# Graph layer with experts on one core: two buffers of gated rows, and 18 tiles' rows stored in DRAM and added after the node passes

### What is the reference?

```python
xn = _layernorm(x)                                          # 6250 rows of 256
x = x + gnn(xn, src, dst, edge_weight) + mix(xn)            # 106,250 edges; linear attention
xt = _layernorm(x)
top_p, top_idx = top_k(softmax(xt @ Wr + br), 2)
weights = top_p / top_p.sum(-1, keepdims=True)
y_e = gelu((xt_ln * ln_g[e] + ln_b[e]) @ W1[e] + b1[e]) @ W2[e] + b2[e]    # 8 experts, hidden 1024
out = x + sum over a token's two experts of weight * y_e[token]
```

### What was edited?

There are two `yg` buffers and two `tokn` buffers, used in turn; the copy of the tokens moves from VectorE to ScalarE. Tiles 0 to 17 are no longer added in their passes: SyncE stores their gated rows in a table in DRAM (`ytab`), reads them back into 12 buffers of SBUF (`back`), six of them during the last nodes and the others later, and GpSimd adds them to `out` then, in the order of `TAIL`: tiles 0 to 5 between the last slot scatters, tiles 6 to 17 after slot scatter 48 and ahead of tiles 37 to 55. The 17 tiles 18 to 34 are added in their passes as before. In passes with no add the slot scatters stand between the gather halves, not inside the first half. The pad rows are written once `s_bases` is given, no longer after the whole list.

```diff
+NSTORE = 18
+ADD0 = 48
+TAIL = ([("slots", 45), ("tile", 0), ("tile", 1), ("tile", 35), ("slots", 46), ("tile", 2), ("tile", 3), ("tile", 36), ("slots", 47),
+         ("tile", 4), ("tile", 5), ("slots", 48)] + [("tile", j) for j in range(6, NSTORE)])
...
-    yg = xin[:, :, :].rearrange("p b d -> p (b d)").bitcast(F32)[:, 0:2 * D].rearrange("p (a d) -> p a d", a=2)
+    yg = [xin[:, 2 * b:2 * b + 2, :].rearrange("p b d -> p (b d)").bitcast(F32).rearrange("p (a d) -> p a d", a=2) for b in range(2)]
...
+    out_order = list(range(NSTORE, EIT - TLAG)) + [t for what, t in TAIL if what == "tile"] + list(range(NKEEP, PAIRS))
+    order = {j: at for at, j in enumerate(out_order)}
...
+        def y_store(j, b):
+            sp.wait_ge(s_yg, j + 2)
+            sp.dma_start(ytab[bass.ds(j * 2 * P, 2 * P), :].rearrange("(a p) d -> p a d", p=P), yg[b]).then_inc(s_ys, 16)
+        def y_back(j):
+            if j == 0:
+                sp.wait_ge(s_ys, 32 + 16 * NSTORE)
+            if j == 5:
+                sp.wait_ge(s_idx, 2 * EIT + 2)
+            if j == 6:
+                sp.wait_ge(s_sT, NT)
+            if j >= NBACK:
+                sp.wait_ge(s_add, ADD0 + 32 * order[j - NBACK] + 32)
+            sp.dma_start(back[j % NBACK], ytab[j * 2 * P:(j + 1) * 2 * P, :].rearrange("(a p) d -> p a d", p=P)).then_inc(s_yb[j % NBACK], 16)
...
-        with sp.Fori(SEL0 + 2, FULL - 1) as n:
+        with sp.Fori(0, NSTORE // 2) as k:
+            for b in range(2):
+                n = 2 * k + SEL0 + 2 + b
+                node(n, s=n - SEL0, j=n - (SEL0 + 1), store=b)
+        with sp.Fori(SEL0 + 2 + NSTORE, FULL - 2) as n:
             node(n, s=n - SEL0, j=n - (SEL0 + 1))
+        n = FULL - 2
+        node(n, s=n - SEL0, j=n - SEL0 - 1)
+        for j in range(6):
+            y_back(j)
...
-        sp.wait_ge(s_list, 1)
-        e = tile_w1(NSEL, 1)
+        sp.wait_ge(s_bases, 1)
         for k in range(NEXP):
             r = sp.value_load(basei[0:1, k:k + 1], min_val=0, max_val=ZROW)
             sp.dma_start(slots[bass.ds(r, 2 * P), :].rearrange("(a p) d -> p a d", p=P), padrow[:, :, :]).then_inc(s_pads, 16)
+        sp.wait_ge(s_list, 1)
+        e = tile_w1(NSEL, 1)
...
         tile_rows(NSEL + 2, 1)
+        for j in range(6, NBACK):
+            y_back(j)
         for k in range(NPOST):
...
+            for j in range(NBACK + 2 * k, min(NBACK + 2 * k + 2, NSTORE)):
+                y_back(j)
...
-        def tile_out(j, source, tok=None):
-            pool.wait_ge(s_yg, j + 2)
-            if tok is None:
-                tok = toki[:, j, :]
+        def tile_out(j, source, tok, position, back_=False):
+            if back_:
+                pool.wait_ge(s_yb[j % NBACK], YB0[j % NBACK] + 16 * (j // NBACK) + 16)
             else:
-                pool.wait_ge(s_tok, j + 1)
+                pool.wait_ge(s_yg, j + 2)
...
-            pool.wait_ge(s_add, 32 * j + 16)
+            pool.wait_ge(s_add, 32 * position + ADD0)
...
-        with pool.Fori(CTX_IT + 3, TLAG) as i:
-            gathers(i, 0, lambda: scatters(i - (CTX_IT + 3)))
+        with pool.Fori(CTX_IT + 3, TLAG + NSTORE) as i:
+            gathers(i, 0)
+            scatters(i - (CTX_IT + 3))
             gathers(i, 1)
-        with pool.Fori(TLAG, EIT) as i:
-            gathers(i, 0, lambda: scatters(i - (CTX_IT + 3)))
-            tile_out(i - TLAG, yg, tokn)
-            gathers(i, 1)
+        with pool.Fori(0, (EIT - TLAG - NSTORE) // 2) as k:
+            for b in range(2):
+                i = 2 * k + TLAG + NSTORE + b
+                gathers(i, 0, lambda: scatters(i - (CTX_IT + 3)))
+                tile_out(i - TLAG, yg[b], tokn[b], i - TLAG - NSTORE)
+                gathers(i, 1)
+        i = EIT - 1
+        gathers(i, 0, lambda: scatters(i - (CTX_IT + 3)))
+        tile_late(i - TLAG)
+        gathers(i, 1)
+        for what, t in TAIL:
+            if what == "slots":
+                scatters(t)
+            else:
+                tile_late(t)
         for j in range(NKEEP, PAIRS):
-            tile_out(j, late[j - NKEEP])
+            tile_late(j)
...
-            if not (isinstance(j, int) and j >= NKEEP):
-                act.wait_ge(s_add, 32 * j + 16)
+                if stored:
+                    act.wait_ge(s_ys, 16 * j + 16)
+                else:
+                    act.wait_ge(s_ys, 16 * NSTORE + 32)
+                    act.wait_ge(s_add, 32 * (j - NSTORE) + ADD0 - 32)
+                    act.activation(tok, toki[:, bass.ds(j, 1), :].rearrange("p a b -> p (a b)"), ACT.Copy)
...
-        def tokens_next(j):
-            dve.wait_ge(s_add, 32 * j + 16)
-            dve.tensor_copy(tokn[:, :], toki[:, bass.ds(j, 1), :].rearrange("p a b -> p (a b)")).then_inc(s_tok, 1)
```

More of the change, by code:

```diff
@@ L62, in program @@
     slots = nc.dram_tensor("slots", (NEXP * CAP + 2 * P, ROW), F32, kind="Internal").ap()
+    ytab = nc.dram_tensor("y_table", ((NSTORE + 1) * 2 * P, D), F32, kind="Internal").ap()
     wtab1 = nc.dram_tensor("w1_table", (NEXP * P, 2 * W1N), F16, kind="Internal").ap()
@@ L65, in program @@
     with ExitStack() as part:
-        whole(nc, part, xn_table, xn16_table, slots, wtab1, wtab2, x, src, dst, edge_weight, gnn_W1, gnn_b1,
+        whole(nc, part, xn_table, xn16_table, slots, ytab, wtab1, wtab2, x, src, dst, edge_weight, gnn_W1, gnn_b1,
               gnn_W2, gnn_b2, Wqkv, Wout, gamma, Wr, br, ln_g, ln_b, ffn_W1, ffn_b1, ffn_W2, ffn_b2, out)
@@ L84, in __call__, with whole @@
         self.settle()
-def whole(nc, part, xn_table, xn16_table, slots, wtab1, wtab2, x, src, dst, edge_weight, gnn_W1, gnn_b1,
+def whole(nc, part, xn_table, xn16_table, slots, ytab, wtab1, wtab2, x, src, dst, edge_weight, gnn_W1, gnn_b1,
           gnn_W2, gnn_b2, Wqkv, Wout, gamma, Wr, br, ln_g, ln_b, ffn_W1, ffn_b1, ffn_W2, ffn_b2, out):
@@ L235, in whole @@
     bT = dabT[:, 576:592].rearrange("p (c e) -> p c e", c=KC)
-    tokn = dabT[:, 432:434].bitcast(I32)
+    tokn = [dabT[:, 432 + 2 * b:434 + 2 * b].bitcast(I32) for b in range(2)]
     cur = sb("cur", [P, NEXP])
@@ L258, in whole @@
     late += [view.bitcast(F32).rearrange("p (a d) -> p a d", a=2)
-             for view in (xin[:, 2:4, :].rearrange("p b d -> p (b d)"), hot[0][:, :, :, :].rearrange("p k t w -> p (k t w)"),
+             for view in (xin[:, 0:2, :].rearrange("p b d -> p (b d)"), hot[0][:, :, :, :].rearrange("p k t w -> p (k t w)"),
                           hot[1][:, :, :, :].rearrange("p k t w -> p (k t w)"))]
+    back = [view.rearrange("p (a d) -> p a d", a=2)
+            for view in (wkv[:, 0, :, :].rearrange("p c n -> p (c n)").bitcast(F32),
+                         wkv[:, 1, :, :].rearrange("p c n -> p (c n)").bitcast(F32),
+                         ek[:, :, :].rearrange("p a d -> p (a d)"),
+                         xT[:, :, :, :, :].rearrange("p h a c n -> p (h a c n)").bitcast(F32),
+                         v[:, :, :, :].rearrange("p h c n -> p (h c n)")[:, 0:2 * D], srcT[:, 0:2 * D])]
+    back += [acc_flat[:, 9216 + k * 2 * D:9216 + (k + 1) * 2 * D].rearrange("p (a d) -> p a d", a=2) for k in range(6)]
+    NBACK = len(back)
     psE = [banks[0], banks[1]]
@@ L355, in whole @@
     s_gr = sem("s_gr")
-    s_front, s_back, s_router = sem("s_front"), sem("s_back"), sem("s_router")
+    s_front, s_rear, s_router = sem("s_front"), sem("s_rear"), sem("s_router")
     s_lnT, s_lnc = sem("s_lnT"), sem("s_lnc")
@@ L364, in whole @@
     s_xe, s_b2 = ([sem(f"s_{n}{h}") for h in range(2)] for n in ("tile_rows", "tile_b2"))
-    s_add, s_tok = sem("s_added"), sem("s_tokens_next")
+    s_add, s_ys = sem("s_added"), sem("s_ystored")
+    s_bases = sem("s_bases")
+    s_yb = s_x + s_cl + s_tab[1:2]
+    YB0 = [16] * 7 + [16 * -(-(NT - b) // XB) for b in range(XB)] + [32 * 4]
+    assert len(s_yb) == len(YB0) == NBACK
     s_Yh = sem("s_tile_Yhalf")
@@ L369, in whole @@
     s_list, s_pads, s_lc = sem("s_list"), sem("s_pads"), sem("s_lc")
+    out_order = list(range(NSTORE, EIT - TLAG)) + [t for what, t in TAIL if what == "tile"] + list(range(NKEEP, PAIRS))
+    order = {j: at for at, j in enumerate(out_order)}
+    assert len(order) == PAIRS
     def not_first(j):
@@ L417, in _ @@
         expert_load(0)
+        for k in range(2):
+            sp.dma_start(ytab[(2 * NSTORE + k) * P:(2 * NSTORE + k + 1) * P, :], zeros[:, 0:D]).then_inc(s_ys, 16)
         sp.dma_start(out[N:N + P, :], zeros[:, 0:D]).then_inc(s_out, 16)
@@ L494, in expert_store, with node @@
                 expert_load(e + 1)
-        def node(n, s=None, j=None, e=None):
+        def node(n, s=None, j=None, e=None, store=None):
             last = isinstance(n, int) and n == FULL
@@ L509, in node @@
                 tile_w2(j)
+            if store is not None:
+                y_store(j - 1, store)
             if e is not None:
@@ L599, in _ @@
             pool.dma_start(slots[NEXP * CAP + k * P:NEXP * CAP + (k + 1) * P, :], padrow[:, k, :]).then_inc(s_sc[k], 16)
```

(52 more changed lines are left out.)

### Where does the old version spend its time?

How to read it: one execution, slowest core, us unless ns; L and a number is a source line. 1 busy time by engine, 2 the same in 40 slices (tenths; PEclk the granted TensorE clock), 3 DMA queues, 4 the chain that set the end, 5 groups by cost and what they waited for, 6 DMA issues and landing times. The chain is left out here.

```text
span 1867.5 us, 43728 instructions
## 1 busy us (share of the span) xinstructions
PE 1445.0 (77%) x13365; PEld 1208.3 (65%) x13365; DVE 1244.5 (67%) x4130; ACT 804.7 (43%) x1694; POOL 1169.4 (63%) x1078
## 2 busy tenths in 40 slices
PE   2449967777787878778787787877778778859996
PEld 1226746666676667667676666766667667647995
DVE  6965556777786668666786767866668666644442
ACT  1424423433344445444454444544445444535663
POOL 1435677777767777777777777777777776121232
PEclk9969976767678888787797877977888787889998
DMA  6654437778566576565765657656576666467884
GB/s 215 207 169 142 141 106 255 253 251 289 190 201 200 171 212 189 176 201 170 211 196 170 207 166 207 191 174 199 170 211 189 174 205 168 125 180 232 259 251 122
DMA packets 167867, 361.51 MB, mean 194 GB/s; under 512 B 25648, under 2 KB 119274, under 8 KB 151430
## 3 DMA queue, kind: packets, MB, share of 16 engines
q1 hardware_dynamic: 102772, 220.81, 36.0%
q0 software_dynamic: 61296, 137.20, 27.1%
q10 hardware_dynamic: 3746, 2.83, 0.5%
HBM read 294.42 MB, written 66.32 MB: 193 GB/s over the span
## 5 line engine op out<-in xcount | busy, mean ns | idle before, releaser
L630 POOL DMA_INDIRECT got<-xn_table,idx x832 | 854.1, 1027 | 334.5 <-issue 234.9
L1512 PE MATMUL bank<-arena,stage 128*128 128x256 f16 x1968 | 290.0, 306 | 0.3 <-ACT arena L793 0.3
L1512 PEld LDWEIGHTS bank<-arena,stage 128*128 128x128 f16 x1968 | 220.0, 113 | 61.0 <-issue 11.2
L1512 PE MATMUL bank<-stage,arena 128*128 128x256 f16 x1968 | 223.4, 274 | 7.0 <-DMA stage<-w_table 7.0
L1512 PE MATMUL bank<-hot,got 128*128 128x64 f16 x4992 | 185.7, 198 | 43.6 <-DMA got<-xn_table,idx 38.1
L1512 PEld LDWEIGHTS bank<-hot,got 128*128 128x128 f16 x4992 | 176.6, 102 | 59.1 <-DMA got<-xn_table,idx 44.5
L1512 PEld LDWEIGHTS bank<-stage,arena 128*128 128x128 f16 x1968 | 190.9, 98 | 29.9 <-issue 7.2
L641 POOL DMA_INDIRECT slots<-row,slot x98 | 103.3, 1054 | 102.2 <-DVEq L1295 78.8
L793 ACT ACTIVATE arena<-bank,dabT 128x256 f32<-128x256 f32 x328 | 133.6, 472 | 56.5 <-PE bank L1512 55.8
L660 POOL DMA_INDIRECT out_dram<-xin,dabT x76 | 123.8, 1629 | 44.3 <-issue 22.2
L1104 DVE TENSOR_TENSOR hot<-mask,wT 128x512 f16<-128x512 f16 x210 | 144.1, 690 | 1.0
(11 more groups left out here) (287 smaller groups left out, 3020.1 us busy)
## 6 DMA issues: line engine op xcount, KB each, us to landing
stage<-w_table SPq DMA_DIRECT2D x96, 1024.0 KB, 6.8
stage<-in_L_ffn_W_dram SPq DMA_DIRECT2D x16, 1024.0 KB, 11.6
w_table<-arena SPq DMA_DIRECT2D x16, 1024.0 KB
arena<-w_table SPq DMA_DIRECT2D x16, 1024.0 KB, 5.7
arena<-slots SPq DMA_DIRECT2D x56, 260.0 KB, 3.4
got<-xn_table,idx POOLq DMA_INDIRECT x832
arena<-in_L_ffn_b_dram SPq DMA_DIRECT2D x56, 128.0 KB, 6.1
acc<-in_x_dram SPq DMA_DIRECT2D x6, 1024.0 KB, 16.0
```

The costliest lines, as they stand in the source:

```text
L630: pool.indirect_dma_start(out=got[h][:, k, :], out_offset=None, in_=xn16_table[:, :], in_offset=bass.IndirectOffsetOnAxis(ap=idx[h][:, k:k ...
L1512: return pe.matmul(o, lhsT, rhs, start=start, stop=stop, **kw)
```

### How long did it take before?

| what | value |
|---|---|
| median of three runs | 1868.8 us (1866.31 to 1871.85) |
| the profiled execution: time, span | 1869.27 us, 1867.5 us |
| mean granted clock of TensorE | 0.825 |
| busy share PE / PEld / DVE / ACT / POOL | 77% / 65% / 67% / 43% / 63% |
| 760 to 1000 us: PE / DVE / POOL busy of 240 us | 194.01 / 173.16 / 178.54 us |
| 1580 to 1868 us: PE / DVE / POOL busy of 288 us | 240.44 / 133.78 / 71.72 us |
| 1580 to 1868 us: granted clock, DMA share | 0.91, 0.66 |

### What was predicted before the run?

It took GpSimd to set the pace in expert-tile passes, the node chain to limit the saving there, and GpSimd's serial adds to end the tail: 1869 - 62 + 76 = 1883 us, range 1843 to 1922.

### What happened to the run time?

The kernel now needs 1.3% more time.

The changed kernel took 1892.8 us, the median of four runs (1888.15 to 1895.76), against 1867.6 us for the kernel before (1865.94 to 1871.85): a ratio of 1.0126, 95% interval 1.0103 to 1.0148. That is slower, clear of the noise, and by less than 2%. The forecast was 1883 us.

What follows compares the result with a forecast made beforehand.

Steps and rivals of the forecast that it cites:

- the passes would gain 62 us: Passes with an expert tile: 48 us from 18 stored passes plus 14 us from the 17 others.
- the tail would lose 76: Tail: GpSimd's serial adds replace TensorE as its end, and the last three nodes lose some us; plus 76 us.
- The adds would pile up in the tail and end the kernel: Tail: after tile 6, 31 tiles follow in order, ending at 1903 to 1934 against 1861 before.
- 7.5 us a tile: Tail: mixed time per tile's adds, between 6.5 us undisturbed and 11.2 us beside weight loads; 31 tiles end at 1934.
- the 11.2 us case: Tail: the longest time of a tile's adds beside weight loads, against 6.5 us undisturbed.
- 1700 was forecast: Tail: tile 6 can be added only after its read, issued after the load at 1684.36, so about 1700, old clock.
- The 18 stored passes would save 2.7 us each, 48 us, bounded by the node chain: Stored passes: adds cost 3.9 us a pass, but the node chain limits the saving to about 2.7 us, 48 us in all.
- The pair of copies 26.5 us apart: Before the first add, two node tiles stood 26.5 us apart, taken as the node chain's limit on passes without adds.
- The second buffer would give 0.8 us in each of 17 passes, 14 us: Passes with adds: second buffer and the wait leaving VectorE take perhaps 0.8 us from each of 17, 14 us.
- only 28.5 and 25.7 us: Expert-tile passes: GpSimd's waits for VectorE in 900 us; its busy and issue times were said to fill nearly all.
- The last three node tiles would lose some us: Last three nodes: slot scatters 46 and 47 stand behind adds whose rows must first be read back; some us lost.
- The strongest way to a faster kernel: Adds run at 6.5 us throughout, tail costs 42 us, passes gain 65: 1846 us; faster overall had chance 0.29.

### Why was the forecast right, and which terms were off?

The forecast added two terms: the passes would gain 62 us, and the tail would lose 76. The direction and the mechanism of the loss were right. That the sum came within 10 us of the measured time was luck: the passes gained 87.7 us (49.1 + 38.6), 26 more than forecast, and the tail lost 105 us, 29 more. The two misses nearly cancel. The start and the first ten node tiles lost another 7.7 us that wasn't in the sum.

**The main cause of the slower time is GpSimd's queue of adds at the end.** Each tile's add waits until the one before has landed, since two tiles can hold the same token. Deferring tiles 6 to 17 to the end made that a queue of 31 tiles that begins late. TensorE's last product came 67 us earlier than before (1784.1 against 1851.5 us), and the kernel ended 108.6 us behind it instead of 16.0. With those twelve adds left out, and nothing else, the kernel took 1798.6 us instead of 1892.8. With the reads back left out as well it took 1801.1 us, so the reads aren't it.

**The adds would pile up in the tail and end the kernel: right.** The tail was forecast at plus 76 us and came to plus 105 (12.0 - 4.4 + 5.1 + 92.6). The mis-sized term is the time of one add: 7.5 us a tile was taken as a mean over 31, and it was 8.6, 11.2 us for the 13 beside weight loads and 6.6 us for the rest. The 7.5 would have needed only some 7 tiles at 11.2 us (7 x 11.2 + 24 x 6.5 = 234). In the trace before, GpSimd mostly waited for ScalarE's rows in the tail, and for a landed add in the 11.2 us case; with adds issued whenever the last one lands, it was the rule there. What the sum left out is that TensorE works off a tile every 11.0 us in that stretch (164.7 / 15). At 11.2 us an add, GpSimd can't catch up while the weights are loaded, so the twelve extra tiles wait until the loads end, and 15 tiles were still to be added when TensorE was done. The start was well placed: tile 6 was added at 1624 us, which is 1692 on the time axis of the trace before (node tile 48 came 68 us earlier), and 1700 was forecast.

The Trainium skill, page "DMA: Bandwidth & Descriptors", section "Rules for kernel authors", says that an accumulating DMA reads its destination and writes it later with nothing holding the bytes in between, so that the earlier DMA's semaphore must be waited for. By that rule the serial queue can't be had cheaper by dropping the wait. No run here shows what happens without the wait.

The Trainium skill has, on the same page, section "Anatomy of one DMA — SWDGE (gpsimd) path", a fit for a DMA issued from GpSimd, about 2.0 us plus bytes over 436e3, which gives an estimate of 2.3 us for 128 KB. The trace doesn't bear that out for these adds: GpSimd waited 3.0 to 3.4 us after the second issue in all but the last of the quiet turns, and 7.1 to 9.9 us in most tiles beside the weight loads; the measurement decides.

**The 18 stored passes would save 2.7 us each, 48 us, bounded by the node chain: right.** They saved 49.1 us. From 600 to 1500 us GpSimd waited 42.7 us for VectorE's indices, nearly all of it in these passes (1.2 us fell into 1100 to 1480 us), so it wasn't GpSimd that set the pace in them. The pair of copies 26.5 us apart was a fair sample of what the chain does without an add. The deferral gives this by itself: with one buffer and the deferral these passes took 26.2 us.

**The second buffer would give 0.8 us in each of 17 passes, 14 us: wrong, it was 38.6 us.** The step that failed is that GpSimd's waits for VectorE were set aside as small ("only 28.5 and 25.7 us"). They come to 54.2 us in 30.9 passes, 1.8 us a pass, and that is what the second buffer alone gave in each of 35 passes. Beside the deferral it was 2.3 us in each of the 17 (38.6 / 17), for 0.8 forecast. GpSimd's own work is the rest, 29.1 - 1.8 = 27.3 us, and the passes with two buffers took 27.1 to 27.5 us. So GpSimd was near its pace, but late each time because others were. The waits of the kernel before, 1100 to 1480 us, 13 passes:

```profile
ACT xin L819 <- DMA out_dram<-xin,dabT: 60.6, 7, 9.5
...
PEld bank L1512 <- ACT x2T L873: 52.7, 13, 7.6
PE bank L1512 <- ACT x2T L873: 48.4, 10, 7.3
...
POOL slots L641 <- DVEq L1295: 12.9, 7, 2.3
POOL got L630 <- DVE idx L1090: 12.2, 13, 1.9
```

and of the changed kernel, the same stretch, 14 passes, all with an add:

```profile
POOL got L687 <- issue: 65.5, 215, 0.3
...
PE bank L1588 <- DMA got<-xn_table,idx: 43.4, 36, 3.7
...
POOL got L687 <- DVE idx L1173: 1.2, 4, 0.3
PE bank L1588 <- ACT x2T L948: 0.4, 1, 0.4
```

In every second pass ScalarE waited up to 9.5 us for the landed add of the tile before, with its copy `x2T` for the node tile right behind in its queue. TensorE waited up to 7.3 us for that copy, VectorE came late with slots and indices, and GpSimd waited for these: a loop through four engines. With the second buffer TensorE's 48.4 us fell to 0.4 us, and GpSimd's two waits from 25 to 1.2 us. Only then does GpSimd's own work set the pace, and TensorE waits for gathered rows.

With the second buffer alone, every add in its pass, the kernel took 1804.1 us, 64 us less than before. With the same kernel made to wait for the last tile's add, it took 1863.6 us. ScalarE's wait, not VectorE's, was worth 59.5 us.

**What the deferral adds on top of the buffer is small where it helps.** The stored passes stand at 26.3 us with it and at 27.5 us with the buffer alone: 21 us in 18 passes, while the deferral as a whole costs about 89 us (1892.8 - 1804.1). Even with the twelve late adds for nothing it was only 5 us ahead (1798.6 against 1804.1 us). With one buffer and the deferral the kernel took 1922.0 us, 56 us more than before.

**The last three node tiles would lose some us: right, 12.0 us.** GpSimd stood idle for 17.9 us until the first rows were back, and slot scatter 46 came 39 us after scatter 45 instead of 25.

**Not forecast: the place of the slot scatters.** Between the halves they go out four gathers later. With the old place put back the kernel took 1883.8 us instead of 1892.8; the first ten node tiles took 261.5 us instead of 267.1 and the stored passes 463.9 us instead of 473.4. In the stored passes TensorE had waited 44.4 us for the expert tile's rows, read from the slots; with the old place these waits were gone and others had grown in part. The cause in the first ten node tiles stays open. The strongest way to a faster kernel (adds at 6.5 us throughout) didn't come, since two fifths of the queue ran beside the weights at 11.2 us.

### What carries over to other kernels?

An engine that looks saturated can be the last member of a loop: here GpSimd's waits of 1.8 in 29.1 us a pass were the whole gain, 64 us in 35 passes. Before taking work off such an engine, look for the in-order engine that waits for its result in one buffer, and who waits behind that. Work moved to the end must fit there as a chain, not as busy time, and beside what the chain already carries at the pace of the slowest engine: count the items, multiply by issue plus landing under the load of that stretch, and start the count when the first operand is back. If two parts come in one change, price them alone; here the buffer gave 64 us and the deferral, with what came with it, took 89.

### What did the runs show of the hardware?

An indirect add of 128 KB took longer from issue to landing when other transfers ran beside it. In the quiet tail, at 39 GB/s in all, a tile's two adds took 6.6 us a turn; with weights and rows beside them, 255 GB/s in all (1640 to 1770 us), it was 11.2 us, though GpSimd's own part stayed at 1.55 us an instruction. The row of an add on GpSimd's timeline doesn't show this; the idle time before the next one does. The Trainium skill, page "Perfetto Trace Analysis", section "DMA Instruction — SWDGE (GPSIMD)", says that such a row ends when the last descriptor has been generated, not when the data have moved; the trace agrees, with 1.55 us a row at either load.

SyncE's loads bore the additional reads well: twelve reads of 256 KB amid the weights changed TensorE's stretch in the tail by 2 us, and the time not at all.
